# Two SyncE transfers in place of two copies for the mixed matches of each tile

**Profiler page.** How to read it: one execution, slowest core, us unless ns; L and a number is a source line. 1 busy time by engine, 2 the same in 40 slices (tenths; PEclk the granted TensorE clock), 3 DMA queues, 4 the chain that set the end, 5 groups by cost and what they waited for, 6 DMA issues and landing times.

```text
span 369.4 us, 7518 instructions; the slowest of 8 cores (365.6 to 369.4 us)
## 1 busy us (share of the span) xinstructions
PE 328.1 (89%) x2677; PEld 190.4 (52%) x2677; DVE 276.6 (75%) x646; ACT 268.0 (73%) x789; POOL 247.2 (67%) x283
## 2 busy tenths in 40 slices
PE   4986899899989977899999998899999999997855
PEld 4873566566656654799333343434354444353334
DVE  2695877877687753575899778798889888988671
ACT  1344776678667665207746499999999999999981
POOL 3281687557544647305999605689988998899982
PEclk9998999999999999899999999999999999999988
DMA  5250020322403011103000000000000000000000
GB/s 154 104 116 2 2 44 25 61 38 47 84 2 55 3 32 28 30 2 85 1 2 0 0 0 4 0 0 18 0 14 2 15 1 16 1 15 2 15 1 28
DMA packets 7241, 9.68 MB, mean 26 GB/s; under 512 B 1306, under 2 KB 4516, under 8 KB 7204
## 3 DMA queue, kind: packets, MB, share of 16 engines
q1 hardware_dynamic: 6256, 8.66, 10.3%
q10 hardware_dynamic: 948, 0.55, 0.5%
HBM read 3.69 MB, written 1.06 MB: 13 GB/s over the span
## 4 chain that ended last, share of the span: by engine, by line
PE 46%; ACT 30%; DVE 17%; issue 3%; DMA 2%; SPq 1%; POOL 1%
ACT junk L1255 13%; ACT z_ring L1267 8%; PE ps L420 5%; PE ps L698 5%; PE ps L422 4%; PE ps L421 4%; PE ps L599 4%; PE ps L427 4%; DVE z_ring L1069 3%; PE ps L583 2%; PE ps L569 2%; ACT big L1152 2%; PE ps L547 2%; PE ps L766 2%; DVE big L892 2%
## 5 line engine op out<-in xcount | busy, mean ns | idle before, releaser
L1409 POOL TENSOR_TENSOR acc<-z_ring,acc 128x512 f32<-128x512 f32 x69 | 87.9, 1274 | 15.2 <-ACT z_ring L1267 8.2
L1069 DVE SCALAR_TENSOR_TENSOR z_ring<-ps,ssq,rows_bc 128x256 f32<-128x256 f32 x208 | 86.3, 478 | 1.8
L1255 ACT ACTIVATE junk<-ps 128x256 f16<-128x256 f32 x208 | 81.1, 467 | 0.8 <-PE ps L756 0.5
L1267 ACT ACTIVATE z_ring<-z_ring 128x1024 f32<-128x1024 f32 x52 | 59.9, 1158 | 1.1 <-DVE z_ring L1069 1.1
L1255 ACT ACTIVATION_READ_ACCUMULATOR junk<-ps 128x1 f32 x208 | 58.1, 292 | 0.0
L1341 POOL TENSOR_TENSOR big<-big,rz 128x512 f32<-128x512 f32 (+1 forms) x28 | 26.2, 936 | 43.2 <-DVE rz L907 43.0
L753 PE MATMUL ps<-big,ot 128*128 128x512 f16 x104 | 39.5, 380 | 7.4 <-DVE z_ring L1069 7.4
L1392 POOL TENSOR_TENSOR z_ring<-w_taps,feat 128x512 f32<-128x512 f32 x20 | 27.5, 1398 | 19.1 <-ACT feat L1189 19.1
L754 PE MATMUL ps<-big,ot 128*128 128x512 f16 x104 | 39.4, 379 | 0.0
L901 DVE TENSOR_TENSOR big<-ps,big 128x256 f16<-128x256 f32 (+1 forms) x28 | 10.9, 390 | 29.0 <-ACT big L1159 29.0
L1152 ACT ACTIVATE big<-ps 64x512 f32<-64x512 f32 x49 | 28.6, 584 | 2.3 <-PE ps L569 2.0
(11 more groups left out here) (207 smaller groups left out, 847.5 us busy)
## 6 DMA issues: line engine op xcount, KB each, us to landing
z_ring<-z_ring SPq DMA_DIRECT2D x6, 256.0 KB, 3.7
res_even<-z_ring SPq DMA_DIRECT2D x4, 256.0 KB, 4.0
out<-out_sb SPq DMA_DIRECT2D x8, 128.0 KB, 2.1
feat<-in_w_qkv SPq DMA_DIRECT2D x1, 768.0 KB, 8.4
w_taps<-taps_apart SPq DMA_DIRECT2D x12, 64.0 KB, 3.2
res_odd<-z_ring SPq DMA_DIRECT2D x3, 256.0 KB, 4.2
x_pix<-in_x SPq DMA_DIRECT2D x4, 128.0 KB, 5.4
x_pix<-in_x ACTq DMA_DIRECT2D x4, 128.0 KB, 5.0
```

Of the source, the lines that this page charges most:

```text
L1069: last = V.scalar_tensor_tensor(z_ring[:, slot, u, at], ps[:, pair_bank(2 * p + u), at], ssq[:, slot, 2, n:n + 1], rows_bc[:, 0, :], ALU.m ...
L1255: last = A(junk[:, g % 4 * 2 + o, :], ps[:, pair_bank(g), o * C:(o + 1) * C], ACT.Square, accum_out=ssq[:, g // 2 % ZR, 0, n:n + 1])
L1267: A(z, z, ACT.Prelu, alpha=NEG_SLOPE).then_inc(S["l_ready"], 1)
L1409: G.tensor_tensor(acc[:, u, :], *terms, ALU.add).then_inc(S["l_added"], 1)
```

**Timings so far.**

| what | before |
|---|---|
| time, median of 3 runs | 371.06 us |
| span of the profiled execution, slowest core | 369.4 us |
| spans of the 8 cores in it | 365.6 to 369.4 us |
| busy over the span: TensorE, VectorE, ScalarE, GpSimd | 89%, 75%, 73%, 67% |
| busy of 20 us from 290 to 310: TensorE, VectorE, ScalarE, GpSimd | 18.34, 17.09, 19.93, 18.36 us |
| ScalarE copies into `ot_mix` (L1247, L1248), 2 of each | 849 and 841 ns median; at 201.9 and 227.0 us |
| GpSimd copies into `ot_mix` (L1397, L1398), 6 of each | 817 and 827 ns median; 245.3 to 335.0 us |
| first and last matmul that reads `ot_mix` | 214.9 and 353.1 us |
| transfers by SyncE's queue to landing: output stores (128 KB), `w_taps` (64 KB) | 2.1 and 3.2 us |

**Task.**

```python
# x: (8, 32, 32, 256).  First part: x = x + windowed attention of group-normed x.  Then:
def _L1_conv_ref(local_feat, ...):                 # local_feat (b, t=32, nd=32, c=256)
    norm = feat / |feat|
    A = einsum('bnc,cc,bcm->bnm', norm, W, norm^T).reshape(b, n, t, nd)
    top_A = argmax(A, axis=-1)                     # for every token and every row t: its best match
    top_feat = local_feat[b, t, top_A]             # (b*n, t, c)
    y = depthwise conv of 7 taps along t (26 outputs) + conv_b
    ln = layernorm(y) * gamma + beta
    out = mean over the 26 outputs of leaky_relu(ln)
x = x + _L1_conv_ref(_gn(x), ...)
```

**Patch.** The copies on ScalarE and GpSimd go, the stage `mix` leaves the common order, and SyncE starts two transfers for each tile between its other transfers. TensorE waits for the transfers of its buffer by a semaphore for each parity of the tile.

```diff
-NEAR_STAGES = {"sim0": 0, "sim1": 1, "turn": 3, "count": 4, "mix": 6}
+NEAR_STAGES = {"sim0": 0, "sim1": 1, "turn": 3, "count": 4}
-NEAR_FIRST = {..., 13: (0, "count"), 16: (0, "mix"), 19: (1, "sim0"), 22: (1, "sim1")}
-NEAR_SECOND = {0: "turn", 2: "count", 4: "mix"}
+NEAR_FIRST = {..., 13: (0, "count"), 19: (1, "sim0"), 22: (1, "sim1")}
+NEAR_SECOND = {0: "turn", 2: "count"}
...
+        ot_mixed = [S["mixed_even"], S["mixed_odd"]]
...            # SyncE
+            def mix_matches(tile):
+                u = tile % 2
+                sp.wait_ge(S["ot_ready"], tile * 2 + 2)
+                sp.dma_start(ot_mix[0:64, u], ot[0:64, u, 2:2 + MIXED, :]).then_inc(ot_mixed[u], 16)
+                sp.dma_start(ot_mix[64:P, u], ot[64:P, u, 0:MIXED, :]).then_inc(ot_mixed[u], 16)
+            for tile in range(3):
+                mix_matches(tile)
             for t in range(TILES):
+                if 0 < t < TILES - 2:
+                    mix_matches(t + 2)
                 ...   # wait for the output of tile t, store it
...            # TensorE, pair()
                 if a == 1:
-                    pe.wait_ge(S["ot_mixed"], tile + 1)
+                    pe.wait_ge(ot_mixed[u], (tile // 2 + 1) * 2 * 16)
...            # ScalarE, near()
-                elif stage == "mix" and tile < 2:
-                    act.wait_ge(S["ot_ready"], tile * 2 + 2)
-                    A(ot_mix[0:64, u], ot[0:64, u, 2:2 + MIXED, :], ACT.Copy)
-                    A(ot_mix[64:P, u], ot[64:P, u, 0:MIXED, :], ACT.Copy).then_inc(S["ot_mixed"], 1)
...            # GpSimd
-            def mix(tile):
-                u = tile % 2
-                pool.wait_ge(S["ot_ready"], tile * 2 + 2)
-                own(G.tensor_copy(ot_mix[0:64, u], ot[0:64, u, 2:2 + MIXED, :]))
-                G.tensor_copy(ot_mix[64:P, u], ot[64:P, u, 0:MIXED, :]).then_inc(S["ot_mixed"], 1)
-                pool.wait_ge(S["ot_mixed"], tile + 1)
```

More of the change, by code:

```diff
@@ L52 @@
 TERMS = 32
-NEAR_STAGES = {"sim0": 0, "sim1": 1, "turn": 3, "count": 4, "mix": 6}
+NEAR_STAGES = {"sim0": 0, "sim1": 1, "turn": 3, "count": 4}
 NEAR_BEFORE = 9
-NEAR_FIRST = {7: (0, "sim0"), 9: (0, "sim1"), 11: (0, "turn"), 13: (0, "count"), 16: (0, "mix"), 19: (1, "sim0"), 22: (1, "sim1")}
-NEAR_SECOND = {0: "turn", 2: "count", 4: "mix"}
+NEAR_FIRST = {7: (0, "sim0"), 9: (0, "sim1"), 11: (0, "turn"), 13: (0, "count"), 19: (1, "sim0"), 22: (1, "sim1")}
+NEAR_SECOND = {0: "turn", 2: "count"}
 KEYS_AFTER = [3, 4, 5, 6]
@@ L285, in build @@
             su_tap_sel su_term_cols f_mixed_first f_mixed_rest mk_ready mt_hi mt_ready g_ready table_ready g_summed f_hi_ready f_lo_ready
-            a_ready a_eq et_ready et_copied count_ready ot_ready ot_mixed y_ready y_std y_rstd z_even z_odd l_ready l_added acc_folded l_summed sum_taken
-            out_ready last_out_ready stored_even stored_odd dve_own act_own pool_own"""
+            a_ready a_eq et_ready et_copied count_ready ot_ready y_ready y_std y_rstd z_even z_odd l_ready l_added acc_folded l_summed sum_taken
+            out_ready last_out_ready mixed_even mixed_odd stored_even stored_odd dve_own act_own pool_own"""
         S = {n: sem(n) for n in names.split()}
         stored = [S["stored_even"], S["stored_odd"]]
+        ot_mixed = [S["mixed_even"], S["mixed_odd"]]
         x_loaded = [S[f"x_{k}"] for k in range(BLOCKS)]
@@ L1438, in _ @@
                     group(*n)
-                elif kind == "near" and n[0] >= 2 and n[1] == "mix":
-                    mix(n[0])
 def _lay_out(inputs):
```

**Outcome.** The edit hardly moved the run time (-0.41%).

| | before | after |
|---|---|---|
| time, median | 371.06 us | 369.64 us (369.38 to 369.80, 5 runs) |
| ratio, 95% interval | 1 | 0.9959 (0.9948 to 0.9971) |
| span of the profiled execution, slowest core | 369.4 us | 367.8 us |
| busy: ScalarE, GpSimd | 268.0, 247.2 us | 265.0, 237.6 us |
| first square to last leaky ReLU (starts), slowest core | 145.36 us | 143.98 us |

What follows compares the result with a forecast made beforehand. ScalarE was taken to bound the kernel while pairs are made; of tile 1's 1.75 us of copies about 1.2 us should reach the end, all other copies giving nothing: 369.8 us, range 368.8 to 371.0.

Steps and rivals of the forecast that it cites:

- ScalarE sets the pace while the pairs are made: From 214.7 to about 354 us ScalarE bounds the kernel: busy 17.80 of 18.00 us from 232 to 250, GpSimd 14.51.
- Of sixteen copies only the two that ScalarE makes for tile 1 lie on the path: Only ScalarE's pair from 226.97 to 228.72 us is on the chain of waits, which counts 0.69 and 0.84 us of it.
- The 1.7 us of tile 0's copies become idle time: At 201.9 us, in the table stage, TensorE carries the chain, so removing ScalarE's copies there only leaves it idle.
- GpSimd's 9.9 us bring nothing: GpSimd's six copy pairs, 1.64 us each, are off the chain; it mostly waits for ScalarE's leaky ReLU, so nothing is gained.
- Of 1.75 us about 1.2 arrive, since ScalarE runs up against TensorE: After tile 1's copies at 227 us, ScalarE gets ahead and waits for TensorE's pairs; about 1.2 us reaches the end.
- first loss: ScalarE, through at about 229.6 us, waits some 0.4 us for a group's second pair, which leaves TensorE at 230.75.
- second loss: One group after the 0.4 us wait, ScalarE waits another 0.1 to 0.2 us.
- The transfers have time: Tile 1's matches are complete at 225.1 us, first needed at 231.9; a SyncE transfer lands in 2.1 to 3.2 us.
- The strongest way to a slower kernel: Transfers land later; TensorE waits about 0.3 us per tile, 2.1 lost over seven tiles: about 372.0 us; chance of slower 0.07.

**Why the prediction was right, and by how much.**

The prediction said 369.8 us in a range of 368.8 to 371.0; the kernel took 369.64 us. The main cause is that ScalarE no longer makes two copies at 227 us that held back the squares of a group: the part in which the pairs are made, from ScalarE's first square to its last leaky ReLU, called the pair stage here, got 1.38 us shorter on the slowest core. A group is two pairs of outputs; groups count from 0. The prediction's steps one by one.

**ScalarE sets the pace while the pairs are made.** Right. Before, ScalarE was busy 17.80 of the 18 us from 232 to 250 us, and after the change just as much. With these two copies, those of tile 1, done twice on ScalarE the kernel got 1.3 us slower.

**Of sixteen copies only the two that ScalarE makes for tile 1 lie on the path.** Right, and this is the main cause of the measured gain. With only these two replaced by transfers, the kernel took 368.58 us against 370.95 before on the same chip; with the other fourteen replaced and these two left, it took 370.81 (ratio 1.0000). With the two moved to GpSimd and no transfer at all, it took 368.57. The two copies held ScalarE from 226.97 to 228.72 us, while the two pairs that it had to square next had left TensorE by 226.86 and 227.72.

**The 1.7 us of tile 0's copies become idle time.** Right. They stood at 201.9 us in the stage that makes the tables, where TensorE is busy 14.50 of 14.50 us; it still is, and the kernel with all copies but tile 1's replaced gained nothing.

**GpSimd's 9.9 us bring nothing.** Right. GpSimd is 9.6 us less busy over the span, and its additions wait 7.7 us longer (22.9 instead of 15.2). The Trainium skill, "SBUF — State Buffer", section "SBUF: two separate sides", says that GpSimd and VectorE share one pair of ports under an exclusive lock, which a VectorE operation takes only in a two-port mode or with two inputs in SBUF. VectorE's normalizations read one of their two tensors from PSUM, and the trace agrees that GpSimd's copies did not hold them up: before the change four of them took 1.66 us both from 245.65 on, beside GpSimd's copies, and from 243.44 on, ahead of them. Over all 208 of them the mean was 478 ns before and 477 after.

**Of 1.75 us about 1.2 arrive, since ScalarE runs up against TensorE.** The mechanism was right, and this term was a little too small. The prediction wanted ScalarE to wait 0.4 us for the second pair of group 6 and 0.1 to 0.2 us more one group later. Measured on the slowest cores, from the first square root on, group 5, the first behind the copies, ended 1.80 us earlier and group 6 1.34 us earlier. That first loss, 0.46 us, has about the forecast size but lies mostly elsewhere: 0.29 us of it came before group 6's first pair and only the rest before its second. The second loss was 0.03 us (group 7 ended 1.31 us earlier) and did not last, and the last group ended 1.38 us earlier. So the gain in the pair stage was 1.38 us where 1.2 was forecast.

**The transfers have time.** Right. For tile 1 they were issued at 224.30 and 224.80 us; a transfer landed 2.0 to 2.2 us after its issue, all sixteen of them, and the first matmul of tile 1 that reads them came at 231.08. The Trainium skill, "DMA: Bandwidth & Descriptors", section "Rules for kernel authors", advises to issue a transfer early and wait for it late, so that its fixed cost overlaps with compute; these transfers do that, with some 4 us to spare. The strongest way to a slower kernel, a wait of 0.3 us per tile, thus did not come about: TensorE waited for none of them.

**What the prediction left out is the end of the kernel.** After the last leaky ReLU TensorE makes the last sums. From the start of that leaky ReLU to the start of VectorE's last operation the cores of the kernel before took 4.06 to 6.21 us in one execution, and those of the changed kernel 4.69 to 6.35. The difference between cores goes with TensorE's granted clock. Three windows of the slowest core of the kernel before, where that end took 6.19 us (window and length in us; then busy us and count of TensorE, its weight loads, VectorE, ScalarE and GpSimd; granted clock, DMA share, GB/s):

```profile
356.00:358.00 2.00, 0.20 (x1) 0.23 (x2) 1.66 (x5) 2.00 (x9) 1.86 (x3) 0.71 0.00 0
358.00:360.00 2.00, 2.00 (x5) 1.62 (x6) 1.84 (x5) 0.96 (x2) 1.92 (x4) 0.50 0.00 0
360.00:362.00 2.00, 2.00 (x6) 1.57 (x5) 0.00 (x0) 1.06 (x1) 1.86 (x2) 0.50 0.19 66
```

and of the slowest core of the kernel with all copies but tile 1's replaced, where it took 4.06 us:

```profile
356.00:358.00 2.00, 0.55 (x3) 0.52 (x4) 1.58 (x6) 2.00 (x7) 1.86 (x3) 1.00 0.00 0
358.00:360.00 2.00, 2.00 (x11) 1.68 (x9) 1.57 (x4) 0.94 (x2) 1.92 (x3) 1.00 0.00 0
360.00:362.00 2.00, 1.51 (x8) 1.10 (x7) 0.00 (x0) 0.72 (x1) 1.78 (x3) 1.00 0.19 66
```

With the clock at 0.50, 1.2 GHz, TensorE gets through 5 matmuls in the middle one of these windows; at 1.00, 2.4 GHz, through 11. By the Trainium skill, "TensorE: Matmul & The Clock Gate", section "What's actually happening", the clock gate has these two states, and which one holds goes by how busy TensorE has recently been. The trace agrees as far as it goes: whole windows stand at 0.50 or 1.00, and the fall comes where TensorE was busy 0.20 of 2 us.

This end is the likely reason that nearly the same change measured differently. The kernel with only tile 1's copies replaced by transfers took 2.4 us less than the kernel before by the medians, 2.1 by the ratio (0.9944), of which the pair stage explains 1.4. In that kernel's traced execution the end took at most 5.00 us on every core, against 6.19 on the slowest core of the kernel before. A long end goes with a low mean clock. In that comparison the core that ended last had a mean granted clock of 0.982 or less in 26 of 29 executions of the kernel before, but in 4 of 11 with tile 1 alone changed; those 26 took 370.6 to 372.0 us, the other three 369.1 to 370.0. In the change's own comparison the last core of the changed kernel stood at 0.981 in all 5 executions, the end of its slowest core took 6.35 us, about as long as before, and the gain was 1.42 us, about the pair stage's alone. When the whole change ran again on another chip it was 1.85 us faster than the kernel before.

The end can also take gain away. In its traced execution the kernel before kept the clock at 1.00 through the end on two of eight cores (4.06 us), and the kernel with all copies but tile 1's replaced kept it on all eight; the changed kernel, and the kernels with tile 1's copies alone moved, kept it on none, and none of their cores took less than 4.68 us. How the shift of the work and the fall of the clock hang together was not tried, so this part is a correlation and no shown cause. That the forecast came within 0.2 us of the time is therefore partly luck: the prediction counted with no change at the end, and in the traced executions of the change's own comparison the ends of the two slowest cores happened to be about equally long (6.19 and 6.35 us).

**What to carry to other kernels.**

Of work that is moved from two engines to a third, count only what stood where its old engine had a backlog: here 1.75 us of 13.2 us of copies. Then ask which engine is next in line at that moment and by how much it is ahead, since that caps what comes back (1.80 us gained, 0.46 lost one group later). Ask too whether another idle engine would do: with the two copies moved to a waiting GpSimd by two changed conditions, the pair stage took the 143.9 to 144.0 us that it takes with sixteen transfers. And where a result hangs on the slowest of eight cores, compare intervals inside the same stage on all cores: in each kernel, before and after the change, the eight agreed within 0.32 us, when executions of the kernel before spread over 3 us.

**What the runs showed of the hardware.**

Adding two copies to ScalarE's two cost 1.46 us, not 1.75: in the kernel with doubled copies the four started at 227.00, 227.73, 228.61 and 229.36 us, though each is listed with 0.82 to 0.87 us, so the first two overlap by 0.14 us and the last two by 0.09; the two of the kernel before start 0.88 us apart and do not. On one core of that kernel TensorE's granted clock fell to 0.50 after TensorE had been busy 4.50 us of 6 and 1.72 of 3, with waits of 1.71 and 1.07 us; another core, busy 4.51 and 1.72 us with the same waits, stayed at 1.00. The fall came on five of eight cores and cost them some 0.6 us. The final sums take 2 us more or less by the same clock (4.06 to 6.21 us in the kernel before), which is more than the whole change is worth.
